# Neighbour sums moved from a row gather into two passes over edge tiles

### What is the reference?

```python
q = (x1[sub] @ Wq.T + bq).reshape(-1, 8, 64)
k = (x1[obj] @ Wk.T + bk).reshape(-1, 8, 64)
att = ((q * k).sum(-1) / 8.0).T                      # one score for each edge and head
scores = zeros((8, n, n)).at[:, sub, obj].set(att)   # 0 for neighbours that are no edge
scores = where(adj == 0, -inf, scores)               # only neighbours count
scores = scores.at[:, di, di].set(1e-07)
factor = softmax(scores, axis=2).sum(axis=0) / 8     # 2048 x 2048
out = layernorm(x1 + factor @ x1)
```

### Which lines change?

- Units of neighbour sums: each chunk of the gather has four instead of five, and 13 units are put into the first two passes over edge tiles (six behind chunks of the first, seven behind chunks of the second).
- Q rows by one-hot matmul: 43 tiles (places 1, 3, 5 and 7 of chunks 1 to 11) instead of 21 (places 3 and 7). GpSimd gathers the Q rows of 51 tiles instead of 73. K rows get five buffers, Q rows three, instead of four each.
- In each chunk a spread stands at each of the four places, ahead of the transposes of the next chunk at the second; VectorE makes the one-hot tiles after tile 3 instead of tile 4.
- `x1` is reloaded in four parts, the first three as the last block's units release them. ScalarE's copy of the last block of sums stands behind the exponentials.

```diff
-RING = 4
+KR, QR = 5, 3
...
-        FILL = (2, 1, 1, 1)
-        Q_POS = (3, 7)
+        FILL = (1, 1, 1, 1)
+        FILL_LIMITS, FILL_SEGMENTS = (0, 2, 4, 6, 8, 10), (0, 1, 3, 4, 6, 7, 9)
+        Q_POS = (1, 3, 5, 7)
         Q_TILES = [c * CH + p for c in range(1, CHUNKS) for p in Q_POS if c * CH + p < ST]
         Q_ROWS = [t for t in range(ST) if t not in Q_TILES]
...
-            sp.wait_ge(ax_ps, 4 * NB)
-            sp.dma_start(xs, x1_dram.rearrange("(t p) n -> p t n", p=P)).then_inc(x1_back, 16)
+            x1_view = x1_dram.rearrange("(t p) n -> p t n", p=P)
+            for q in range(4):
+                if q < 3:
+                    sp.wait_ge(parts_free, q + 1)
+                else:
+                    sp.wait_ge(ax_ps, 4 * NB)
+                sp.dma_start(xs[:, 4 * q:4 * q + 4, :], x1_view[:, 4 * q:4 * q + 4, :]).then_inc(x1_back, 16)
...
             for t in range(ST):
-                if t >= RING:
-                    pool.wait_ge(rows_used, t - RING + 1)
+                if t >= KR:
+                    pool.wait_ge(rows_used, t - KR + 1)
...
                 if t in Q_ROWS:
-                    g = Q_ROWS.index(t) % RING
+                    g = Q_ROWS.index(t)
+                    if g >= QR:
+                        pool.wait_ge(rows_used, Q_ROWS[g - QR] + 1)
...
             for c in range(CHUNKS):
                 spreads = [n for n, t in enumerate(Q_TILES) if t // CH == c]
                 for place, units in enumerate(FILL):
                     step = sums(units)
+                    if spreads:
+                        spread_queries(spreads.pop(0))
                     if place == 1 and c + 1 < CHUNKS:
                         one_hot_transposed(c + 1)
-                    elif place % 2 == 0 and spreads:
-                        spread_queries(spreads.pop(0))
                 if c:
                     guard_sums(c - 1)
-            step = sums(3)
+            step = sums(1)
             guard_sums(CHUNKS - 1)
-            step = sums(NB * NT)
...
                 if c in (7, CHUNKS - 1):
                     last.then_inc(stat_pe, 1)
+                if c in FILL_LIMITS:
+                    step = sums(1)
...
+                if c in FILL_SEGMENTS:
+                    step = sums(1)
             last.then_inc(stat_pe, 1)
...
-            if done // NT < NB:
-                neighbours_kept(NB)
             act.wait_ge(stat_dve, 1)
...
+            neighbours_kept(NB)
             act.wait_ge(stat_dve, 3)
...
-                    if t % CH == 4 and c + 1 < CHUNKS:
+                    if t % CH == 3 and c + 1 < CHUNKS:
                         one_hot(c + 1)
```

More of the change, by code:

```diff
@@ L201, in build @@
         q_node = [arena[:, 10496 + 512 * u:11008 + 512 * u] for u in range(2)]
-        k_rows = [arena[:, 6144 + 512 * u:6656 + 512 * u] for u in range(RING)]
-        q_rows = [arena[:, 8192 + 512 * u:8704 + 512 * u] for u in range(RING)]
+        k_rows = [arena[:, 6144 + 512 * u:6656 + 512 * u] for u in range(KR)]
+        q_rows = [arena[:, 8704 + 512 * u:9216 + 512 * u] for u in range(QR)]
         Ob = arena[:, 0:6144].bitcast(BF16).rearrange("p (t b) -> p t b", b=P)
@@ L233, in build @@
         v_tmp = tab[:, 6512:6656]
-        ObF = [tab[:, 5488 + 256 * u:5488 + 256 * u + 256].rearrange("p (t e) -> p t e", e=P) for u in range(2)]
+        ObF = [tab[:, 5488 + 512 * u:6000 + 512 * u].rearrange("p (t e) -> p t e", e=P) for u in range(2)]
         g_prod = [tab[:, w:w + 432] for w in (2400, 2832)]
@@ L337, in build @@
         hi_done, r1_ready, mid_done, lo_done = sem("hi_done"), sem("r1_ready"), sem("mid_done"), sem("lo_done")
-        k_in = [sem(f"k_in{u}") for u in range(RING)]
-        q_in = [sem(f"q_in{u}") for u in range(RING)]
+        k_in = [sem(f"k_in{u}") for u in range(KR)]
+        q_in = [sem(f"q_in{u}") for u in range(QR)]
         node_in = [sem(f"node_in{u}") for u in range(2)]
@@ L350, in build @@
         ax_ps, ax_ev = sem("ax_ps"), sem("ax_ev")
-        x1_back = sem("x1_back")
+        x1_back, parts_free = sem("x1_back"), sem("parts_free")
         stat_dve, stat_act, stat_pe = sem("stat_dve"), sem("stat_act"), sem("stat_pe")
@@ L560, in _ @@
             for t in range(ST):
-                if t >= RING:
-                    pool.wait_ge(rows_used, t - RING + 1)
+                if t >= KR:
+                    pool.wait_ge(rows_used, t - KR + 1)
                 nc.gpsimd.indirect_dma_start(
-                    out=k_rows[t % RING], out_offset=None, in_=k_dram,
-                    in_offset=bass.IndirectOffsetOnAxis(ap=srt[:, t, 1:2], axis=0)).then_inc(k_in[t % RING], 16)
+                    out=k_rows[t % KR], out_offset=None, in_=k_dram,
+                    in_offset=bass.IndirectOffsetOnAxis(ap=srt[:, t, 1:2], axis=0)).then_inc(k_in[t % KR], 16)
                 if t in Q_ROWS:
-                    g = Q_ROWS.index(t) % RING
+                    g = Q_ROWS.index(t)
+                    if g >= QR:
+                        pool.wait_ge(rows_used, Q_ROWS[g - QR] + 1)
                     nc.gpsimd.indirect_dma_start(
-                        out=q_rows[g], out_offset=None, in_=q_dram,
-                        in_offset=bass.IndirectOffsetOnAxis(ap=srt[:, t, 0:1], axis=0)).then_inc(q_in[g], 16)
+                        out=q_rows[g % QR], out_offset=None, in_=q_dram,
+                        in_offset=bass.IndirectOffsetOnAxis(ap=srt[:, t, 0:1], axis=0)).then_inc(q_in[g % QR], 16)
             pool.wait_ge(adj8_done, 1)
@@ L772, in neighbour_sums @@
                         last.then_inc(ax_ps, 1)
+                if g == NB - 1 and j % 4 == 3 and j < NT - 1:
+                    last.then_inc(parts_free, 1)
             def node_tiles(c):
@@ L1107, in one_hot_copied @@
                     nc.scalar.copy(ObF[c % 2][:, 0:n, :],
-                                   psb[:, 6, :].rearrange("p (t e) -> p t e", e=P)[:, Q_POS[0]:CH:Q_POS[-1] - Q_POS[0], :][:, 0:n, :]
+                                   psb[:, 6, :].rearrange("p (t e) -> p t e", e=P)[:, 1:CH:2, :][:, 0:n, :]
                                    ).then_inc(obF_sb, 1)
@@ L1425, in scores @@
                 for t in range(c * CH, done):
-                    u = t % RING
-                    dve.wait_ge(k_in[u], 16 * (t // RING + 1))
+                    u = t % KR
+                    dve.wait_ge(k_in[u], 16 * (t // KR + 1))
                     if t in Q_TILES:
@@ L1433, in scores @@
                         g = Q_ROWS.index(t)
-                        dve.wait_ge(q_in[g % RING], 16 * (g // RING + 1))
-                        q_tile = q_rows[g % RING]
+                        dve.wait_ge(q_in[g % QR], 16 * (g // QR + 1))
+                        q_tile = q_rows[g % QR]
                     v.tensor_tensor(prod[t % 2], k_rows[u], q_tile, ALU.mult).then_inc(prod_ready, 1)
@@ L1520, in residual @@
                 if i == 0:
-                    dve.wait_ge(x1_back, 16)
+                    dve.wait_ge(x1_back, 64)
                 dve.wait_ge(r_scaled, i + 1)
```

### Where does the old version spend its time?

The page is one execution under the profiler, slowest core; times in us unless marked ns, Lnnn a source line. Parts: engine busy times, 40 slices in busy tenths (PEclk is TensorE's granted clock), DMA queues, the critical chain, the costliest instruction groups (busy, mean ns, idle before and its releaser), DMA issues.

```text
span 1246.4 us, 14042 instructions
## 1 busy us (share of the span) xinstructions
PE 1085.4 (87%) x3645; PEld 523.6 (42%) x3665; DVE 858.1 (69%) x1489; ACT 328.2 (26%) x539; POOL 654.8 (53%) x602
## 2 busy tenths in 40 slices
PE   3998599999999999999998999877888887659981
PEld 2565454444444444444443444433434333434420
DVE  4822579999999999999758455576666664157765
ACT  1266730020002101100277333310101112033434
POOL 0022344445888887880057770077777777305770
PEclk9999579999999999999999999988989999558996
DMA  8555401111011011001220232267776777604674
GB/s 253 204 223 219 159 18 27 27 33 26 26 42 27 26 26 34 27 26 34 76 69 10 77 115 102 110 179 218 219 219 210 232 212 217 228 9 143 209 207 150
DMA packets 73376, 145.42 MB, mean 117 GB/s; under 512 B 27527, under 2 KB 28756, under 8 KB 70774
## 3 DMA queue, kind: packets, MB, share of 16 engines
q0 software_dynamic: 31168, 68.85, 19.0%
q1 hardware_dynamic: 34934, 71.66, 16.5%
q10 hardware_dynamic: 7232, 4.40, 1.2%
HBM read 127.52 MB, written 17.33 MB: 116 GB/s over the span
## 4 chain that ended last, share of the span: by engine, by line
PE 76%; DVE 7%; POOL 6%; issue 5%; ACT 4%; DMA 2%; SPq 0%; ACTq 0%; DVEq 0%; POOLq 0%
PE ps L689 35%; PE ps L746 9%; PE ps L887 7%; PE ps L769 6%; PE ps L620 5%; POOL arena L563 3%; POOL arena L568 2%; PE ps L697 2%; PE ps L729 2%; DMA arena<-q_dram,srt 1%; PE ps L862 1%; PE ps L622 1%; PE ps L848 1%; ACT arena L929 1%; PE ps L636 1%
## 5 line engine op out<-in xcount | busy, mean ns | idle before, releaser
L689 PE MATMUL ps<-arena 128*128 128x512 f32 x1024 | 441.4, 594 | 1.6 <-DVE arena L1286 1.6
L1286 DVE SCALAR_TENSOR_TENSOR arena<-arena,q_col,adjT 128x512 f32<-128x512 f32 x512 | 372.5, 749 | 38.7 <-PE ps L689 3.6
L689 PEld LDWEIGHTS ps<-arena 128*128 128x128 f32 x1024 | 195.1, 191 | 247.4 <-issue 159.1
L532 POOL DMA_INDIRECT t_dram<-eid,tidx x80 | 91.6, 1145 | 207.4 <-DMA t_dram<-eid,tidx 145.3
L769 PE MATMUL ps<-U,adjT 128*128 128x512 bf16 x495 | 155.4, 394 | 6.4 <-ACT adjT L1116 5.6
L563 POOL DMA_INDIRECT arena<-k_dram,srt x94 | 97.2, 1034 | 98.4 <-DMA k_dram<-arena 63.5
L548 POOL DMA_INDIRECT s_dram<-pay,addr x80 | 86.1, 1076 | 94.8 <-DVE addr L1340 70.8
L541 POOL DMA_INDIRECT ef<-in_adj,fn_i x80 | 105.6, 1321 | 25.8 <-issue 25.8
L538 POOL DMA_INDIRECT t_got<-t_dram,tidx x80 | 104.0, 1300 | 25.5 <-issue 24.1
L746 PE MATMUL ps<-WT,arena 128*128 128x512 f32 x256 | 114.3, 600 | 3.1 <-ACT arena L1063 3.1
L769 PE MATMUL ps<-arena,adjT 128*128 128x512 bf16 x253 | 99.7, 394 | 0.5 <-issue 0.2
(11 more groups left out here) (286 smaller groups left out, 1166.0 us busy)
## 6 DMA issues: line engine op xcount, KB each, us to landing
arena<-in_adj SPq DMA_DIRECT2D x16, 1024.0 KB, 5.3
arena<-r_dram SPq DMA_DIRECT2D x32, 256.0 KB, 3.2
arena<-q_dram SPq DMA_DIRECT2D x21, 256.0 KB, 3.8
adjT<-f_dram SPq DMA_DIRECT2D x4, 1280.0 KB, 8.0
arena<-in_x SPq DMA_DIRECT2D x16, 256.0 KB, 3.1
den<-rden_dram ACTq DMA_DIRECT2D x32, 128.0 KB, 2.9
U<-in_x SPq DMA_DIRECT2D x2, 2048.0 KB, 9.6
x_dram<-arena SPq DMA_DIRECT2D x16, 256.0 KB, 2.1
```

Of the source, the lines that this page charges most:

```text
L532: nc.gpsimd.indirect_dma_start(out=t_dram, out_offset=bass.IndirectOffsetOnAxis(ap=tidx[:, t:t + 1], axis=0), in_=eid[:, t:t + 1], in_offs ...
L689: mm(ps[:, 2 * v + u, :], Us[u][:, j, :], Pw[j % NP_BUF], start=(j == 0), stop=(j == NT - 1)).then_inc(P_free, 1)
L1286: v.scalar_tensor_tensor(out=Pw[j % NP_BUF], in0=r_b[u], scalar=q_col[:, j, ds(hp * 2 + u, 1)], in1=adjT[:, j, ds(b * BLK, BLK)], op0=ALU.max,
```

### How long did it take before?

| | |
|---|---|
| time, median of 3 runs | 1250.3 us (1247.65 to 1250.79) |
| the profiled execution, its own time | 1248.13 us |
| its span in the profile | 1246.4 us |
| PE busy (matmul) | 1085.4 us, 87% |
| VectorE (DVE) busy | 858.1 us, 69% |
| GpSimd (POOL) busy | 654.8 us, 53% |
| ScalarE (ACT) busy | 328.2 us, 26% |
| mean granted TensorE clock | 0.928 |

### What was expected?

It took TensorE's program, with the wait for VectorE's one-hot tiles, to hold gather chunks near 19 us. Units in the passes +34, clock -10, gather -5, tail -4: +15 us, so 1264 us, range 1240 to 1288.

### Did it help?

The kernel now needs 0.77% less time.

The kernel after takes 1238.5 us (median of 4 runs, 1236.95 to 1240.68) where the kernel before, run beside it, takes 1249.4 us: a ratio of 0.9923 with a 95% interval of 0.9899 to 0.9947. It is 10.9 us faster. The prediction was 1264 us, with a range from 1240 us.

What follows compares the result with a forecast made beforehand.

Steps and rivals of the forecast that it cites:

- The passes: First two edge-tile passes: 13 units cost 34 us at full clock, about 10 us given back by a higher clock.
- a higher clock: In the passes: units between edge matmuls keep the granted clock up from 0.50 for most of it, returning about 10 us.
- 44 us for both passes: Time of 188 edge matmuls in the first two passes, at a granted clock of 0.50.
- The gather: Gather chunks stay near 19 us, since 2.6 us of VectorE work can't overlap; about 5 us given back at its ends.
- 1.0 us for a spread: TensorE's time in the gather for each spread of Q rows; four per chunk after the change, 4.0 us.
- GpSimd: In the gather: with 22 gathers fewer, expected no longer to pace; no gain counted in the sum.
- the way to the other side: GpSimd's queue paced the gather: 22 gathers are 30 us, against some 20 us net in passes, 1240 us; faster 0.24.
- The tail of the gather: Behind the gather: shorter end of the sums, with ACT's copies moved away, gives back 4 us.
- The reload in parts: Reload of `x1` in four parts: off the path, no time counted.

### Why was the prediction wrong?

**The main cause of the measured 10.9 us.** Thirteen units of neighbour sums, each 12 dense matmuls of 2.6 us together, were moved out of the gather, whose pace TensorE and GpSimd set at nearly the same length, into the two passes over edge tiles. There the issue of instructions set the pace and TensorE's array stood mostly idle. At the same time GpSimd, which would have held the gather's pace by itself, got 22 gathers fewer. The gather ended 11.1 us earlier and the stretch behind it was 4.5 us shorter; the passes, with 33.7 us of additional matmuls, grew by only 8.1 us. (The traces differ by 7.5 us, the medians by 10.9 us.)

**The passes: wrong mechanism.** This is the step that failed. The prediction charged the 13 units their full 34 us and gave back 10 us for a higher clock: 24 us net. It read a granted clock of 0.50 and "eight in 1.08 us" and joined the two. Measured, the net was 8.1 us, and the clock isn't what set the pace of the edge matmuls (the small one-hot matmuls of these passes): in the kernel after without 12 of the units, eight took 1.07 us at a granted clock of 1.00 and 1.06 us at 0.50. What sets it is the work on registers that goes with each matmul, whose operand or output address comes from a register. With constant offsets in the kernel before, 94 edge matmuls went through in under 3 us instead of 20 us, at a granted clock of 0.50. (The prediction's 44 us for both passes came from a window that ran past the first one's end; they took 40 us.)

The Trainium skill, in Advanced Engine Details and Errata, section Clock Domains, says that TensorE's sequencer isn't behind the clock gate; the equal pace at both levels agrees. The Trainium skill, in TensorE: Matmul & The Clock Gate, section "Wait — 56ns, not 53.3ns?", gives about 25 ns as the least distance from matmul to matmul; the 0.027 us here is close to that, at the lower of the two levels. No run shows whether it is that limit.

So the passes had 1.67 us of issue work a chunk of eight edge matmuls (1.08 us, and 0.59 us in which registers are loaded), and the array was mostly free. Behind a unit the next chunks' matmuls stand ready and go through at once. The chain of waits in the first pass after (start, length, engine, tile, line, count; L777 is a unit):

```profile
1050.70 2.61 PE ps L777 x12
1053.31 0.76 PE ps L857 x16
1054.07 2.61 PE ps L777 x12
1056.68 0.91 PE ps L857 x16
1057.59 2.61 PE ps L777 x12
```

From unit to unit, with two chunks between, it is 3.37 and 3.52 us, and two chunks of issue work alone are 3.34 us. The 2.61 us of the unit are all but free. In the second pass some units have one chunk between them, 1.67 us of issue work for 2.6 us of matmuls, and the unit sets the pace:

```profile
1076.92 2.60 PE ps L777 x12
1079.52 0.19 PE ps L873 x8
1079.71 2.60 PE ps L777 x12
1082.32 0.60 PE ps L873 x16
1082.92 2.60 PE ps L777 x12
```

2.79 us over one chunk, 3.21 us over two. That is part of why this pass grew by 5.4 us and the first by 2.7 us. The clock has a share too, but in the units: the first unit of each pass came behind a stretch in which TensorE waited for VectorE, ran at a granted clock of 0.60 and 0.50, and took 4.3 and 5.1 us on the chain instead of 2.6. That is up to 4.2 of the 8.1 us, an estimate from these lengths. With the same 13 units in one block ahead of the passes the kernel took 1258.5 us, 20 us more: the issue work can't hide behind a unit that isn't beside it.

**The gather: right reasoning, terms too large.** The prediction held that a one-hot step just behind a spread (the matmul that spreads Q rows to edges) keeps a chunk at 19 us. The wait is there, 2.7 us from the end of the spread to the start of the transposes. But it put 4.0 us for four spreads and, as an estimate, 2 us for transposes and guard sums; on the chain these are 3.44 us (4 x 0.86) and about 0.8 us (0.62 and 0.18). An undisturbed chunk then takes 10.4 + 3.4 + 0.8 + 2.7 = 17.3 us, as the trace shows, not 19 us. The mean was 18.24 us, in part because in three of nine chunks the unit behind the wait took 4.28 us, at a granted clock of about 0.6. The prediction had 5 us from the gather, and 11.1 us came. Its 1.0 us for a spread was busy time (21.5 us over 21 spreads); the next unit starts 0.86 us after the spread does.

**GpSimd: dismissed too early.** The prediction said that GpSimd no longer paces and gave its relief no weight, except as the way to the other side, at 1240 us. The measured 1238.5 us lies beside that figure by luck: it was made of 30 us from GpSimd's gathers less some 20 us for the passes, where the runs show 15.6 us less 8.1 us. In the gather before it was nearly as tight as TensorE:

```profile
L563 POOL DMA_INDIRECT arena<-k_dram,srt x83 | 85.2, 1026 | 29.0 <-issue 23.2 <-DVE WT L1438 5.8
...
L568 POOL DMA_INDIRECT arena<-q_dram,srt x63 | 66.5, 1055 | 19.2 <-issue 19.2
```

(Groups of the gather before, 842 to 1046 us: count, busy time, mean in ns, idle time and its causes.) Without the 5.8 us of waiting for buffers these are 194 us for 146 gathers, 1.33 us each: 14 a chunk make 18.6 us of the 19.1. With the units moved and the Q rows fetched as before, the kernel took 1249.1 us, no change, and its chunk was 18.8 us, GpSimd's 14 gathers. With 22 Q gathers replaced by spreads and the units left in the gather, it took 1265.3 us. Each half alone gains nothing or loses; the two together gain, because two engines paced the stage at nearly the same length. After the change GpSimd has slack: it waits 22.9 us for rows to be used, where it waited 5.8. The buffers (five and three instead of four each) and the place of the one-hot step changed together with the Q gathers; no run separates them.

**The tail of the gather: right in size, and in part by luck.** A shorter end of the sums and ScalarE's copies moved away were forecast at 4 us; from the last score to the first pass it was 11.5 us before and 7.05 us after. The copies are shown. Before, these stood on the chain behind the last guard sums:

```profile
1051.29 2.05 ACT adjT L1116 x4
...
1053.36 1.28 ACT L1135
```

After, they are gone from it, and from the last guard sums to the first pass it is 2.35 us instead of 5.4. The shorter sums gave little: from the last one-hot step to the last guard sums TensorE took 26.2 us instead of 27.2, though two units were gone. With the units alone moved, the copies were off the chain too (2.3 us), but those sums took 28.8 us, and from the last score to the first pass it stayed at 11.3 us.

**The reload in parts** was put off the path, and in the kernel after it is. No run undid it alone. In the kernel before with constant offsets, where the passes were short, the reload in one piece of 27.6 us stood on the chain of waits, so the parts could matter once the passes are cut; that was not tried.

Taken together: the passes were 16 us too dear and the gather 6 us too small a gain; 22 us off 1264 gives 1242 us, near the measured 1238.5 us; the rest is the difference between the traces and the medians.

### What carries over to other kernels?

A busy TensorE is not a busy array: look at the "issue" rows and at register instructions between small matmuls before the clock is blamed, and try how long the stage takes with constant addresses. If issuing paces a stage, dense matmuls with fixed addresses fit between its chunks for little, but only when spread among them. Where two engines each need nearly the whole period of a stage, relieve both in one change, since here each half by itself measured as nothing (1249.1 us) or as a loss (1265.3 us). Price a term of several records by their starts on the chain of waits, not by their busy time.

### What did the runs show of the hardware that was not expected?

- An edge matmul (128 x 128 weights, 8 or 25 columns, bf16) whose address comes from a register took about 0.134 us, and the gap at each load of eight registers 0.59 us. With constant addresses the gaps were gone and a matmul took 0.027 to 0.031 us, at a granted clock of 0.50.
- How far the issue of instructions ran ahead of the array: 19 edge matmuls stood ready behind a block of 34 us of matmuls, and 19 also behind the single unit of 4.3 us in the kernel without 12 units. What limits it to 19 was not tried.
